# The retention stage of a perceiver kernel: one block of engine programs in place of five, with value and gate projections interleaved with the rotations

### What does this kernel compute?

```python
def _L1_attn_ref(hidden_states, Wq, Wk, Wv, Wg, Wo, g_norm_w):   # NH = 8, DQK = 16, DV = 32
    q = (hidden_states @ Wq).reshape(b, l, NH, DQK)
    k = (hidden_states @ Wk).reshape(b, l, NH, DQK)
    v = (hidden_states @ Wv).reshape(b, l, NH, DV)
    q = rope(q)
    k = rope(k)
    ...
    scores = jnp.einsum('bhqd,bhkd,hqk->bhqk', q * DQK ** (-0.5), k, decay)
    o = jnp.einsum('bhqk,bhkd->bhqd', scores, v)
    o = jnp.transpose(o, (0, 2, 1, 3))
    o = o * jax.lax.rsqrt(jnp.mean(o * o, axis=-1, keepdims=True) + EPS) * g_norm_w
    g = hidden_states @ Wg
    o = o.reshape(b, l, VDIM) * (g * jax.nn.sigmoid(g))
    return o @ Wo
...
    x = x + _L1_attn_ref(_layernorm(x, axis=-1), ...)
    x = x + _L1_ffn_ref(_layernorm(x, axis=-1), ...)
```

### Which lines change?

The five blocks become one. TensorE's program takes, for each quarter of the tokens, the four projections for queries and keys and then the value and gate projections of two tile pairs; the former keep to banks 0 to 3, the latter to banks 4 to 7, and both wait for their readers by semaphores. VectorE rotates and then gates each quarter; ScalarE copies values, takes the gates' tanh and spreads the queries. Scores, weighted sums, turns and output projections follow in the same program, each behind counts in place of a block's end. The scaled results go to the places of the rotated queries (`c.XN`) and keys (`k_rot`), and the scaling of one quarter follows the mean squares of the next. A quarter's turns and the output projection of the quarter before alternate. Removed lines are left out below, save one.

```diff
...
         qr, kr, QB = c.XN[:, :, :].rearrange("p t d -> p (t d)"), m.sb("k_rot", [128, T * 128]), m.sb("q_blocks", [128, HH, T * 128])
...
-        O, ms = V, m.sb("ms", [128, 3, T * NH])
+        ms = m.sb("ms", [128, 3, T * NH])
...
         OT = P[:, :, :].rearrange("p t n -> p (t n)")[:, 0:2 * T * 128].rearrange("p (j n) -> p j n", j=2)
...
+        OH = (qr.rearrange("p (t d) -> p t d", d=256), kr[:, :].rearrange("p (t d) -> p t d", d=256))
+        def o_tiles(t, n):
+            return OH[t // HALF][:, t % HALF:t % HALF + n, :]
         with nc.Block() as block:
             @block.tensor
             def _(pe):
...
+                def rotate(q):
                     for k, n in enumerate(w):
...
+                        if q > 0 and k in (0, 2):
+                            pe.wait_ge(roped, 2 * (q - 1) + k // 2 + 1)
+                        nc.tensor.matmul(bank[k][:, :], w[n][:, :], c.XNT[:, 512 * q:512 * q + 512], start=True, stop=True).then_inc(qk_mm, 1)
+                def values_gates(n):
                     for k, wt in enumerate((wv, wg)):
...
+                        if n >= 2:
+                            pe.wait_ge((v_out, g_out)[k], n - 1)
                         for t in (2 * n, 2 * n + 1):
...
+                            last = nc.tensor.matmul(bank[4 + 2 * (n % 2) + k][:, 256 * (t % 2):256 * (t % 2) + 256], c.XNT[:, 128 * t:128 * t + 128], wt[:, :], start=True, stop=True)
                         last.then_inc(vg_mm, 1)
...
+                def score(r):
                     for g in range(NG):
                         if r >= 2:
                             pe.wait_ge(p_out, NG * (r - 2) + g + 1)
...
                         last.then_inc(s_mm, 1)
...
+                def weigh(n):
+                    pe.wait_ge(p_out, max(NG * 2 + n + 1, NG * (n // 2 + 1)))
                     for t in (2 * n, 2 * n + 1):
                         for hd in range(NH):
                             for b in (2 * t, 2 * t + 1):
...
                                                         start=True, stop=True)
                     last.then_inc(o_mm, 1)
+                def turn(q):
+                    pe.wait_ge(o_done, 2 * q + 2)
+                    for j in range(2):
+                        for t in range(4 * q, 4 * q + 4):
+                            last = nc.tensor.transpose(bank[2 * q + j][:, 128 * (t % 4):128 * (t % 4) + 128], o_tiles(t, 1)[:, 0, 128 * j:128 * j + 128], c.ident[:, :])
+                        last.then_inc(t_mm, 1)
+                def project(q):
+                    pe.wait_ge(t_act, 2 * q + 2)
+                    for t in range(4 * q, 4 * q + 4):
+                        for j in range(2):
+                            last = nc.tensor.matmul(bank[2 * q][:, 128 * (t % 4):128 * (t % 4) + 128], OT[:, j, 128 * t:128 * t + 128], wo[:, j, :], start=(j == 0), stop=(j == 1))
+                    last.then_inc(y_mm, 1)
+                pe.wait_ge(loaded, 16 * (len(loads) + 1))
+                for q in range(4):
+                    rotate(q)
+                    values_gates(2 * q)
+                    values_gates(2 * q + 1)
+                pe.wait_ge(roped, 8)
+                pe.wait_ge(blocked, 8)
+                score(0)
+                pe.wait_ge(v_out, 8)
+                pe.wait_ge(g_out, 8)
+                for r in range(1, 4):
+                    score(r)
+                for n in range(T // 2):
+                    weigh(n)
+                pe.wait_ge(half_set, 1)
+                for q in range(4):
+                    turn(q)
+                    if q > 0:
+                        project(q - 1)
+                project(3)
             @block.scalar
             def _(act):
                 sq = QB[:, :, :].rearrange("p h n -> p (h n)")
+                for q in range(4):
+                    for n in (2 * q, 2 * q + 1):
+                        act.wait_ge(vg_mm, 2 * n + 1)
+                        nc.scalar.activation(V[:, 2 * n:2 * n + 2, :], bank[4 + 2 * (n % 2)][:, :].rearrange("p (t d) -> p t d", t=2), ACT.Copy).then_inc(v_out, 1)
+                        act.wait_ge(vg_mm, 2 * n + 2)
+                        nc.scalar.activation(G[:, 2 * n:2 * n + 2, :], bank[5 + 2 * (n % 2)][:, :].rearrange("p (t d) -> p t d", t=2), ACT.Tanh, scale=0.5).then_inc(g_act, 1)
+                    act.wait_ge(roped, 2 * q + 1)
+                    for hh in range(HH):
+                        nc.scalar.activation(QB[:, hh, 512 * q:512 * q + 512], qr[:, 512 * q:512 * q + 512], ACT.Copy, scale=head[:, hh:hh + 1]).then_inc(blocked, 1)
                 for n in range(T // 2):
                     act.wait_ge(o_mm, n + 1)
                     nc.scalar.activation(sq[:, 512 * n:512 * n + 512], bank[n][:, :], ACT.Square).then_inc(o_sq, 1)
+                for n in range(T // 2):
+                    j, q = n % 2, n // 2
+                    act.wait_ge(t_mm, n + 1)
+                    nc.scalar.activation(OT[:, j, 512 * q:512 * q + 512], bank[n][:, :], ACT.Copy).then_inc(t_act, 1)
             @block.gpsimd
             def _(pool):
+                pool.wait_ge(half_set, 1)
                 for n in range(4):
                     pool.wait_ge(o_ms, n + 1)
                     part = slice(4 * NH * n, 4 * NH * n + 4 * NH)
...
             @block.vector
             def _(dve):
                 link = Chain(dve, own)
...
+                cs, sn = (v[:, :].unsqueeze(1).to_broadcast([128, 8, S]) for v in (cosT, sinT))
                 sq = QB[:, :, :].rearrange("p h n -> p (h n)")
...
+                def rotate(q):
+                    for k, dst in enumerate((qr, kr)):
+                        straight, swapped = (bank[2 * k + x][:, :].rearrange("p (b s) -> p b s", s=S) for x in range(2))
+                        dve.wait_ge(qk_mm, 4 * q + 2 * k + 2)
...
+                def gate(n):
+                    dve.wait_ge(g_act, n + 1)
+                    g2 = G[:, 2 * n:2 * n + 2, :].rearrange("p t d -> p (t d)")
+                    nc.vector.scalar_tensor_tensor(out=g2, in0=g2, scalar=1.0, in1=bank[5 + 2 * (n % 2)][:, :], op0=ALU.add, op1=ALU.mult).then_inc(g_out, 1)
+                def decayed(r):
...
+                def meansq(n):
...
+                def scale(m):
+                    dve.wait_ge(o_rs, m + 1)
+                    for n in (2 * m, 2 * m + 1):
+                        o2 = o_tiles(2 * n, 2).rearrange("p t d -> p (t d)")
+                        rs = ms[:, 2, 2 * NH * n:2 * NH * n + 2 * NH]
+                        link(nc.vector.tensor_tensor(o2.rearrange("p (h d) -> p h d", d=DV), bank[n][:, :].rearrange("p (h d) -> p h d", d=DV), bc(rs, DV), ALU.mult))
+                        nc.vector.tensor_tensor(o2, o2, G[:, 2 * n:2 * n + 2, :].rearrange("p t d -> p (t d)"), ALU.mult).then_inc(o_done, 1)
                 for q in range(4):
...
+                    rotate(q)
+                    gate(2 * q)
+                    gate(2 * q + 1)
+                for j in range(2):
+                    nc.vector.tensor_scalar(wo[:, j, :], woraw[:, j, :], gcol[:, 0:1], 0.5, ALU.mult, ALU.mult)
+                nc.vector.memset(big_half[:, :], -0.5).then_inc(half_set, 1)
+                for r in range(4):
+                    decayed(r)
+                for n in range(4):
+                    meansq(n)
+                    if n > 0:
+                        scale(n - 1)
+                scale(3)
                 for q in range(4):
                     dve.wait_ge(y_mm, q + 1)
                     xs = c.X[:, 4 * q:4 * q + 4, :]
...
+                    nc.vector.tensor_tensor(xs, bank[2 * q][:, :].rearrange("p (t d) -> p t d", d=D), xs, ALU.add).then_inc(added, 1)
```

More of the change, by code:

```diff
@@ L1384, in _ @@
+                        nc.tensor.matmul(bank[k][:, :], w[n][:, :], c.XNT[:, 512 * q:512 * q + 512], start=True, stop=True).then_inc(qk_mm, 1)
+                def values_gates(n):
                     for k, wt in enumerate((wv, wg)):
-                        if n >= 4:
-                            pe.wait_ge((v_out, g_out)[k], n - 3)
+                        if n >= 2:
+                            pe.wait_ge((v_out, g_out)[k], n - 1)
                         for t in (2 * n, 2 * n + 1):
-                            last = nc.tensor.matmul(bank[4 * k + n % 4][:, 256 * (t % 2):256 * (t % 2) + 256], c.XNT[:, 128 * t:128 * t + 128], wt[:, :], start=True, stop=True)
+                            last = nc.tensor.matmul(bank[4 + 2 * (n % 2) + k][:, 256 * (t % 2):256 * (t % 2) + 256], c.XNT[:, 128 * t:128 * t + 128], wt[:, :], start=True, stop=True)
@@ L1461, in _ @@
                 link = Chain(dve, own)
-                link.n = 8
+                cs, sn = (v[:, :].unsqueeze(1).to_broadcast([128, 8, S]) for v in (cosT, sinT))
                 sq = QB[:, :, :].rearrange("p h n -> p (h n)")
-                for n in range(4):
+                def rotate(q):
+                    for k, dst in enumerate((qr, kr)):
```

(17 more changed lines are left out.)

### What did one profiled run look like?

The page is one execution under the profiler, slowest core; times in us unless marked ns, Lnnn a source line. Parts: engine busy times, 40 slices in busy tenths (PEclk is TensorE's granted clock), DMA queues, the critical chain, the costliest instruction groups (busy, mean ns, idle before and its releaser), DMA issues. The chain is left out here.

```text
span 2303.7 us, 52683 instructions
## 1 busy us (share of the span) xinstructions
PE 1972.4 (86%) x21353; PEld 1522.4 (66%) x21576; DVE 1413.6 (61%) x4247; ACT 1013.7 (44%) x1956; POOL 922.9 (40%) x668
## 2 busy tenths in 40 slices
PE   0899898998965333899999999999999999777998
PEld 0798898998964231466666666666666666575665
DVE  1678878778765222666666666666666665644444
ACT  0334434344331111466666666666666666312221
POOL 0667768677641336333443334433344331030000
PEclk9999999998986665799999999999999999857999
DMA  8006115051003124556655556544665441002000
GB/s 258 1 1 202 29 59 172 2 186 45 1 2 93 43 56 109 132 125 144 144 118 120 124 144 144 121 119 123 144 144 121 120 107 44 18 2 62 1 1 19
DMA packets 118802, 207.33 MB, mean 90 GB/s; under 512 B 12672, under 2 KB 77216, under 8 KB 118560
## 3 DMA queue, kind: packets, MB, share of 16 engines
q1 hardware_dynamic: 117536, 201.86, 34.1%
q0 software_dynamic: 1024, 2.10, 0.4%
HBM read 117.82 MB, written 4.26 MB: 53 GB/s over the span
## 5 line engine op out<-in xcount | busy, mean ns | idle before, releaser
L1206 DVE CUSTOM_DVE_ANT_0 ma_masked_scores<-ma_scores,ma_mask_bias 128x512 bf16<-128x512 f32 (+1 forms) x1024 | 558.6, 573 | 344.4 <-PE ma_scores L1127 341.4
L1274 ACT ACTIVATE ma_eT<-ma_scoresT 128x512 f32<-128x512 f32 (+1 forms) x832 | 481.0, 596 | 168.9 <-PE ma_scoresT L1146 147.1
L1146 PEld LDWEIGHTS ma_scoresT<-ma_q_blocks,ma_k_stack 99*128 99x128 bf16 (+1 forms) x3328 | 259.0, 99 | 177.2 <-issue 20.7
L1127 PE MATMUL ma_scores<-ma_k_stack,ma_q_blocks 96*128 96x512 bf16 (+1 forms) x1024 | 338.6, 342 | 11.1 <-DMA ma_k_stack<-ma_k_parts 3.7
L1146 PE MATMUL ma_scoresT<-ma_q_blocks,ma_k_stack 99*128 99x128 bf16 (+1 forms) x3328 | 322.4, 218 | 13.1 <-issue 0.7
L546 PE MATMUL sa_scores<-sa_qT,sk_ctxT 128*128 128x64 f32 x2496 | 295.0, 280 | 1.1 <-ACT sa_qT L393 1.1
L546 PEld LDWEIGHTS sa_scores<-sa_qT,sk_ctxT 128*128 128x128 f32 x2496 | 293.1, 198 | 1.9 <-ACT sa_qT L393 1.9
L1073 POOL CAST ma_k_parts<-ma_k_rest 128x1601 bf16<-128x1601 f32 x32 | 48.6, 1518 | 553.3 <-DVE ma_k_rest L1196 553.3
L1144 PE MATMUL ma_scoresT<-ma_eyes,ma_mask_bias 128*128 128x512 bf16 (+1 forms) x609 | 231.2, 380 | 0.0
L1157 PE MATMUL ma_sums<-ma_eT,ma_v 128*17 128x128 f32 x6656 | 219.4, 274 | 0.0
L1082 POOL TENSOR_SCALAR ma_mask_bias<-ma_mask_raw 128x1601 bf16<-128x1601 int32 x32 | 180.3, 5634 | 63.5 <-PE ma_scoresT L1146 63.1
(11 more groups left out here) (282 smaller groups left out, 3031.5 us busy)
## 6 DMA issues: line engine op xcount, KB each, us to landing
ma_k_stack<-ma_k_parts SPq DMA_DIRECT2D x384, 200.1 KB, 4.3
sk_ctxT<-in_ctxT SPq DMA_DIRECT2D x32, 800.5 KB, 6.9
ma_ctxT<-in_ctxT SPq DMA_DIRECT2D x32, 800.5 KB, 6.9
ma_mask_raw<-in_mask SPq DMA_DIRECT2D x64, 400.2 KB, 6.5
sk_pn<-in_ctx SPq DMA_DIRECT2D x32, 768.0 KB
ma_q_stack<-ma_k_stack SPq DMA_DIRECT2D x12, 256.0 KB
tm_w<-in_ew SPq DMA_DIRECT2D x24, 128.0 KB
cm_wi<-in_wi SPq DMA_DIRECT2D x1, 2048.0 KB, 10.3
```

The costliest lines, as they stand in the source:

```text
L1127: nc.tensor.matmul(S1[r % 2][:, 0:w], Q[k][0:ROWS, 4 * a + j, :], KS[k][0:ROWS, 4 * a + j, o:o + w], start=True, stop=True).then_inc(score ...
L1146: last = nc.tensor.matmul(out[0:h, 128 * j:128 * j + 128], KS[kb][0:ROWS + 3, 4 * av + j, 128 * ch:128 * ch + h], Q[kb][0:ROWS + 3, 4 * av ...
L1206: nc.vector.tensor_tensor_reduce(out=masked[r % 2][:, 0:w], in0=S1[r % 2][:, 0:w], in1=mb[k][:, o:o + w], scale=1.0, scalar=-3e38, op0=ALU ...
L1274: nc.scalar.activation(ET[g % NE][0:h, :], S2[g % 3][0:h, :], ACT.Exp).then_inc(exped, 1)
```

### How long did it take before?

| | us |
|---|---|
| median of 3 runs (2308.87 to 2309.17) | 2309.05 |
| the profiled execution's own time | 2305.45 |
| its span in the profile | 2303.7 |
| TensorE (PE) busy, matmuls | 1972.4 (86%) |
| VectorE (DVE) busy | 1413.6 (61%) |
| ScalarE (ACT) busy | 1013.7 (44%) |
| GpSimd (POOL) busy | 922.9 (40%) |

### What happened to the run time?

Change in run time: -0.9%.

| | before | after |
|---|---|---|
| median | 2309.09 us (2308.87 to 2309.17) | 2288.19 us (2287.65 to 2289.41) |
| ratio to before | | 0.991, interval 0.9893 to 0.9928 |
| span of the profiled execution | 2303.7 us | 2287.7 us |
| from the retention's first projection to its last sum into `x` | 106.36 us | 86.66 us |

The kernel became faster by 20.9 us at the medians. The retention itself is 19.70 us shorter in the two profiles; the stages ahead of it, whose programs are the same, took 3.27 us longer in the execution profiled after (the first projection begins at 1978.88 us, before at 1975.61), and what follows took 0.43 us longer.

What follows compares the result with a forecast made beforehand. No engine was taken to be full: each stage waits for one engine, then for a block boundary. Savings of 7 + 1 + 9.5 = 17.5 us, all on the path, gave 2291.5 us, between 2287.5 and 2297.5.

Steps and rivals of the forecast that it cites:

- Ahead of the scores: Projections and rotations: interleaved, VectorE's 22 us and ScalarE's 15 fit under TensorE's 28; 37.1 us become about 30, 7 saved.
- Ahead of the sums: Between scores and weighted sums: only the block boundary there goes, saving 1.06 us.
- Behind the sums: Scaling, turns, output projections: earlier scaling and less work behind it save 11 us at full clock, 5 at half; 9.5 entered.
- the allowance of 1.5 us for a low clock: Behind the sums: 9.5 us entered in place of 11, in case the clock stays at half during turns and projections.
- 6.1 had been reckoned: Behind the last scaling: a quarter of the turns and two projections, 1.6 + 3.6 us, and 0.9 for the last sum.
- Scores and sums stayed as they were: Scores and weighted sums: unchanged by the change, the sums at 27.52 us and a clock of 0.50.
- a trait of stages of small matmuls: Stages of small matmuls run at half clock; dense projections ran at 1.00.
- The rival, an interleaved stage at half clock (2319 us): Interleaved projections and rotations: half clock makes their 28 us 56, time 2319 us; given little chance, slower overall 0.02.

### Why the prediction of 2291.5 us held, and where its steps were off

The kernel became faster by 20.9 us (2309.09 to 2288.19), because TensorE and VectorE no longer stop at block ends inside the retention: the stage went from 106.36 to 86.66 us in the profiles, 19.70 us where 17.5 were forecast. The other 1.2 us of the medians are not placed in any stage. The largest share lies behind the weighted sums. The stretch from their end to the last sum into `x` went from 27.30 to 15.84 us, and with a block's end put back ahead of the turns, and all else as changed, it was 25.17 us again.

- **Ahead of the scores, 7 us were forecast and 7.17 measured, but the reason given was right only in part.** The forecast had VectorE's and ScalarE's work fit under TensorE's 28 us once the two kinds of projection alternate, then 2 us of waiting for the last query blocks. So it was: TensorE was busy for 27.79 of 27.90 us, then paused 2.00 us. But taking away the blocks' ends pays nearly as much without the interleaving. With all rotations first and the value and gate projections behind them, in the same single block, the first score came after 30.16 us, against 29.78 interleaved and 36.95 before. Of these 6.79 us, 3.09 come from TensorE going on to the values while VectorE still rotates (16.25 us after the first projection in place of 19.34). Another 1.73 come from the value and gate projections themselves (13.91 us in place of 15.64: before, they began behind a pause of 5.37 us, and their stretch reads 0.90), and 1.97 from the pause ahead of the scores, which is gone in that order. Interleaving shortens this part by 2.4 us more when the pause is alike: 27.72 against 30.16 us without it, 29.78 against 32.26 us with it. In the changed kernel 2.00 us of that are lost again to the pause, which comes from ScalarE copying values ahead of the query blocks.
- **Ahead of the sums, 1.06 us were forecast and 1.07 came.** TensorE goes from the scores into the sums without a pause.
- **Behind the sums, 9.5 us were entered and 11.46 came; this is the term that was mis-sized.** The forecast had 11 us at full clock and 5 at half, and entered a figure between them, so the step that failed is the allowance of 1.5 us for a low clock. In fact the clock was back at 1.00 ahead of the last scaling: the first two turns began at 0.50, directly behind the sums, and the stretch from 2054.5 us on reads 1.00. Of TensorE's work behind the last scaling only a turn and two projections were left, and the stage ended 5.45 us after that scaling; 6.1 had been reckoned, with a turn of 1.6 us at half clock, where the last turn took 1.09. Early turns are the main part of the 11.46 us: with a block's end put back ahead of the turns only 2.13 of the 11.46 us were kept; with the results in the values' place again 3.65 us were given back; and with all turns ahead of all projections 5.01 us (these two in one run each). These shares overlap and do not add up.
- **Scores and sums stayed as they were, as forecast, but not for the reason given.** The prediction took half clock for a trait of stages of small matmuls. The runs show that it is not one here. Without TensorE's pause ahead of the scores, the same instructions ran at a granted clock of 1.00: the scores took 8.59 us in place of 13.58, the sums 15.12 in place of 27.52. Two runs tie this to the pause and not to the order of the projections. Interleaved as changed, but with the query blocks ahead of the values on ScalarE, there was no pause, the clock stayed at 1.00 to the end of the sums, and the kernel took 2274.67 us. With the projections behind the rotations and a pause of 2.03 us put back by one wait, the clock fell to 0.52 in the scores and 0.50 in the sums, and the kernel took 2292.77 us, against 2277.62 without that wait. The kernel before paused 1.97 us at that place and the changed one 2.00 us, so both pay, and the measured difference between them holds nothing of it. That this step came out as forecast is luck: the change took away one pause at that place and put another of the same length there, and with the other order on ScalarE the kernel took 2274.67 us, below the forecast range of 2287.5 to 2297.5.
- **The rival, an interleaved stage at half clock (2319 us), did not occur.** The interleaved projections' stretch reads 1.00 throughout. The lines that the prediction names for the half clock show how long the sums take and no clock; the 0.50 is that of the sums' stretch in the kernel before.

The Trainium skill's page "TensorE: Matmul & The Clock Gate" says in its section "HAM oscillation — how this bites in real kernels" that TensorE, made to wait some microseconds for data between bursts of matmuls, starts the next ones at the lower clock. The trace agrees in part: a pause of 2.0 us ahead of the scores cost the clock, but in the changed kernel the pause and the first 2 us of the scores still read 1.00, and the fall came in the next 2.5 us (0.64), while matmuls followed each other without a gap. Part 1 of that page gives this clock gate two states, 1.2 and 2.4 GHz. The trace agrees: the stretches around that one read 1.00 and 0.50, and 0.64 stands where the clock went from the one to the other.

What stays open is why the clock that has fallen does not come back in 13 us of scores and 27.5 us of sums, in which TensorE shows no gap, while it came back in the first turns and projections behind them. Nor does the length of a pause alone decide. Ahead of the last turn TensorE paused 2.76 us in the changed kernel, and that turn (1.09 us) and the projections behind it ran at 1.00; with the query blocks first on ScalarE it paused 2.51 us there, and the turn took 1.78 us. Shown is only that the pause ahead of the scores costs the clock in these kernels: each of the six profiled with it (1.97 to 2.03 us) lost the clock in the scores, and neither of the two without it did.

### What carries over to other kernels?

Where a stage ends in several steps that run by quarters, let the early quarters go through all of them while the last one still waits for its slowest engine: only the last quarter's share should stand behind the last result (27.30 to 15.84 us here). Read a stage that runs at half clock together with what TensorE did just ahead of it: here a pause of 2 us made 41.0 us of the 23.6 us of scores and sums behind it. One order on ScalarE that closed the pause took 12.77 us more off the retention (86.66 to 73.89 us), where the whole change had taken 19.70. A term of a sum that depends on the clock is better entered as two cases with chances than as a figure between them.

### What did the runs show of the hardware that was not expected?

- Matmuls with a 32x64 or 64x64 weight and 128 or 32 columns (the scores and the sums) ran at 1.00 where the engine came to them without a pause (8.59 and 15.12 us), and at 0.50 for most of their time where it had paused 2.0 us ahead of them (13.58 or 15.38 us, and 27.52). Both states lasted to the end of the sums, as far as the stretches show.
- A power on GpSimd over 128x32 elements took 5.4 us, in each of the four calls of a run. The first three stayed hidden while the sums took 6.9 us a quarter. With the sums at full clock the four powers became the chain (21.60 us back to back), and the tail grew from 15.84 to 22.53 us, 5.04 of these 6.69 us up to the last power's end. So of 17.4 us won in scores and sums only about 11 remained.
